# Self attention of a decoder layer: one vector operation ahead of another, and the output weights split in other steps

**Profile.** How to read it: one execution, slowest core, us unless ns; L and a number is a source line. 1 busy time by engine, 2 the same in 40 slices (tenths; PEclk the granted TensorE clock), 3 DMA queues, 4 the chain that set the end, 5 groups by cost and what they waited for, 6 DMA issues and landing times. The chain is left out here.

```text
span 1419.8 us, 24596 instructions
## 1 busy us (share of the span) xinstructions
PE 1312.8 (92%) x7941; PEld 711.9 (50%) x7941; DVE 1025.0 (72%) x1966; ACT 810.5 (57%) x1464; POOL 371.0 (26%) x605
## 2 busy tenths in 40 slices
PE   7988999999999999998788999999879999999974
PEld 4444444444444444443344555555446556666751
DVE  5847777777777777778788787888777565666636
ACT  5437666666666666667556575665744444555522
POOL 5402020101111110102367464654336000000042
PEclk9999999999999999999999999999989999999987
DMA  9627676767675757597353533534675865667641
GB/s 254 179 67 147 121 148 111 155 112 149 114 149 111 150 108 153 106 184 139 86 119 66 133 77 70 135 69 99 101 214 207 290 181 171 220 224 240 231 128 61
DMA packets 447644, 205.13 MB, mean 144 GB/s; under 512 B 396864, under 2 KB 411200, under 8 KB 447552
## 3 DMA queue, kind: packets, MB, share of 16 engines
q1 hardware_dynamic: 444416, 195.62, 58.4%
q0 software_dynamic: 2560, 8.39, 1.8%
q10 hardware_dynamic: 576, 0.00, 0.0%
HBM read 87.38 MB, written 16.45 MB: 73 GB/s over the span
## 5 line engine op out<-in xcount | busy, mean ns | idle before, releaser
L1616 DVE SCALAR_TENSOR_TENSOR X<-xa_SC,xa_rs,X 128x1024 f16<-128x1024 f32 x128 | 164.4, 1284 | 98.5 <-issue 97.8
L1416 ACT ACTIVATE X<-xa_SC,xa_rs 128x1024 f16<-128x1024 f32 x128 | 147.1, 1149 | 110.4 <-POOL xa_rs L1063 110.4
L1270 PE MATMUL xa_psS<-xa_KT,xa_QT 128*128 128x512 f16 x768 | 186.4, 379 | 6.0 <-DVE xa_mn L1658 4.6
L1282 PE MATMUL att_psO<-wide,xa_V 128*128 128x512 f16 x768 | 172.6, 381 | 8.0 <-DMA wide<-X 8.0
L1063 POOL TENSOR_SCALAR xa_rs<-xa_rc,flag 128x1 f32<-128x1 f32 x128 | 34.2, 267 | 517.7 <-DVE xa_rc L1609 517.7
L1658 DVE CUSTOM_DVE_ANT_0 xa_SC<-xa_psS,maskb 128x1024 f32<-128x1024 f32 x128 | 155.0, 1211 | 5.3 <-PE xa_psS L1270 3.1
L1438 ACT ACTIVATE xa_SC<-xa_SC,xa_mn 128x1024 f32<-128x1024 f32 x128 | 145.5, 1136 | 14.3 <-DVE xa_mn L1658 14.2
L1282 PEld LDWEIGHTS att_psO<-wide,xa_V 128*128 128x128 f16 x768 | 74.3, 98 | 102.5 <-issue 16.9
L1270 PEld LDWEIGHTS xa_psS<-xa_KT,xa_QT 128*128 128x128 f16 x768 | 73.4, 98 | 90.6 <-DVE xa_mn L1658 9.4
L1438 ACT ACTIVATE sa_SC<-sa_SC,sa_mn 128x128 f32<-128x128 f32 (+3 forms) x128 | 71.4, 558 | 70.1 <-DVE sa_mn L1658 69.9
L2160 PE MATMUL rmoe_psU<-rmoe_XGT,W 128*128 128x352 f16 (+6 forms) x768 | 108.9, 291 | 2.2 <-issue 2.2
(11 more groups left out here) (326 smaller groups left out, 2301.7 us busy)
## 6 DMA issues: line engine op xcount, KB each, us to landing
first<-in_L_ffn_w_dram SPq DMA_DIRECT2D x12, 2048.0 KB
W2raw<-in_L_ffn_w_dram SPq DMA_DIRECT2D x8, 2048.0 KB, 9.2
expert_rows_dram<-zeros SPq DMA_DIRECT2D x10, 512.0 KB, 5.1
xa_WPraw<-in_L_xattn_Wq_dram SPq DMA_DIRECT2D x8, 512.0 KB, 11.7
xa_WOraw<-in_L_xattn_Wo_dram SPq DMA_DIRECT2D x8, 512.0 KB, 4.7
first<-in_L_ffn_wq_dram SPq DMA_DIRECT2D x4, 1024.0 KB, 7.6
first<-in_L_ffn_wo_dram SPq DMA_DIRECT2D x4, 1024.0 KB, 5.6
first<-in_L_ffn_w_dram SPq DMA_DIRECT2D x8, 512.0 KB, 4.9
```

Of the source, the lines that this page charges most:

```text
L1270: last = nc.tensor.matmul(psS[j % NSC][:, c:c + cw], QT[b][:, hq, g, t * P:(t + 1) * P], KT[b][:, hk, c:c + cw], start=(q == 0), stop=(q = ...
L1282: last = nc.tensor.matmul(psO[:, c:], V[b][:, hv, blk, :], PT[g % NPT][:, blk, hp, c:], start=(blk + q == 0), stop=(blk == NBLK - 1 and q ...
L1416: nc.scalar.activation(PN[j % NPN][:, 0:w // P, 0, :], by_block(SC[j % NSC], w), ACT.Identity, scale=rs[:, j % 4:j % 4 + 1]).then_inc(norm ...
L1616: nc.vector.scalar_tensor_tensor(out=PN[j % NPN][:, 0:w // P, 1, :], in0=by_block(SC[j % NSC], w), scalar=rs[:, j % 4:j % 4 + 1], in1=PN[j ...
```

**Old kernel.**

- time, median of 3 runs: 1408.0 us (1406.62 to 1409.16)
- span of the profiled execution: 1419.8 us
- busy in the span: PE, DVE, ACT, POOL: 1312.8 us (92%), 1025.0 (72%), 810.5 (57%), 371.0 (26%)
- self attention, 860 to 935 us: PE, DVE, ACT, POOL busy of 75 us: 72.12, 60.61, 47.33, 39.62; granted PE clock 1.00

**Task.**

```python
q = apply_rope((x @ wq).reshape(b, s, H, HD), cos, sin)
k = apply_rope((x @ wk).reshape(b, s, KV, HD), cos, sin)
v = (x @ wv).reshape(b, s, KV, HD)
# k and v repeated for the 4 query heads that share them
scores = jnp.einsum('bqhd,bkhd->bhqk', q, k) / np.sqrt(HD)
scores = jnp.where(causal[None, None], scores, jnp.finfo(scores.dtype).min)
probs = jax.nn.softmax(scores, axis=-1)
out = jnp.einsum('bhqk,bkhd->bqhd', probs, v).reshape(b, s, H * HD)
return out @ wo
```

**Patch.** In self attention, DVE's operations of a step change places: the low half of a head's output comes ahead of the projection's or output's work (`jobs`) of the step before, in place of behind it. In cross attention, which is not causal, nothing changes, since its `LAG` is 0. The four quarters of the output weights are split in steps 0, 1, 2 and 5 of an odd half, in place of 0, 1, 2 and 3; the choice of steps is shared by ACT (high) and POOL (low).

```diff
+        wo_steps = (0, 1, 2, 5) if causal else tuple(range(NWO))
+
         def step_pieces(kv, b, j, last_kv):
             i = j - first_piece
             if b == 0 and not last_kv and 0 <= i < NWP:
                 return "wp", i, kv * NWP + WP0 + i
-            if b == 1 and j < NWO:
-                return "wo", j, kv * NWO + j
+            if b == 1 and j in wo_steps:
+                i = wo_steps.index(j)
+                return "wo", i, kv * NWO + i
             return None
...
                         split_low(n - LOW_LAG, m % NS, step_of(m, last)[1])
-                    jobs(h, b, j - LAG, first, last, 0)
+                    if not causal:
+                        jobs(h, b, j, first, last, 0)
                     if not causal and j < NS:
                         reciprocal(n, j)
                     m = j - TAIL - VLAG
...
                         nc.vector.scalar_tensor_tensor(out=OT[mb][:, 1, mg, :], in0=psO[:, :], scalar=1.0 / PSCALE,
                                                        in1=OT[mb][:, 0, mg, :], op0=ALU.mult,
                                                        op1=ALU.subtract).then_inc(o_lo, 1)
+                    if causal:
+                        jobs(h, b, j - LAG, first, last, 0)
                     jobs(h, b, j, first, last, 1)
```

**Estimate beforehand.** The prediction took PE to set the pace where the change acts. Its sum was 1408.0 - 8.8 + 0.5 = 1399.7 us, put at 1400.0 for possible new waits on DVE, with a range of 1396.5 to 1405.0 us.

**Outcome.** The edit saved 0.55% of the run time.

The changed kernel took 1399.8 us (median of 5 runs, 1397.4 to 1402.2) against 1408.3 us for the kernel before in runs beside it: a ratio of 0.9945, 95% interval 0.9929 to 0.9961, or 8.5 us less.

The account below looks back on a forecast made before the run.

Parts of the forecast that it names:

- All six waits vanish, 8.8 us: PE's waits at six halves' first output product, step 9, vanish with the low half ahead of the rope products: 8.8 us.
- The rope products come 0.7 us later, which costs nothing: On DVE, rope products come 0.7 us later at no cost, their results being wanted only when the next half begins.
- Freeing POOL in step 3 is off PE's path: Moving the fourth quarter of the weights frees 1.16 us of POOL in step 3, off PE's path.
- The quarter comes close to its deadline: Moving the fourth quarter of the weights brings it close to its deadline in step 9; no size given.
- The forecast's way of ending slower: Fourth quarter too late in four odd halves: 12 us more waiting, about 3 given back, some 1417 us; slower 0.05.
- Half a microsecond lost in the last half: At the last half's first output product, the later quarter, behind ACT's copy of the head's output, may add 0.5 us.
- Some of the gain may turn into new waits on DVE: New waits on DVE may take some of the gain, so 1400.0 us was forecast in place of the sum, 1399.7.

**Why the prediction was right, and which of its steps were not.**

The main cause of the 8.5 us: PE, the engine that paces self attention, waited once in each of six halves, 8.8 us together, for the low half of the fourth head's output, which DVE held back behind three rope products that PE was not waiting for. With the low half first, all six waits are gone, and the stretch from the first half's delayed `values` to the last half's is 8.9 us shorter, 250.33 against 259.25 us. With the order alone, and the weights split as before, the kernel took 1399.7 us, as the whole change did (1399.8); with the order turned in one step only, the one of the fourth head, 1397.9 us.

- "All six waits vanish, 8.8 us" was right: the list of PE's waits in that stretch had 6.4 and 2.4 us at the output product before, and no such line after. PE is nearly back to back there, so the gain went through to the experts, which began 7.9 us earlier in the trace. That the stretch is 8.9 us shorter, although a wait of 0.7 us is new, is not all of it waiting time: PE was busy 246.00 us in it before and 245.11 after, with 1560 matmuls each time, and why is not shown.
- "The rope products come 0.7 us later, which costs nothing" was right: no wait of PE for a rope product appeared between 772 and 992 us.
- "Freeing POOL in step 3 is off PE's path" was wrong. Before, a rope product on DVE waited about 1.05 us for POOL in each odd half (3.2 us in three), and the low half stood behind that rope product. With the fourth quarter moved and the order left as it was, the odd halves' waits fell from 5.6 to 2.1 us and the stretch by 3.9 us, though the time, 1406.2 against 1407.9 us, can't be told from no change. It did not spoil the sum, because both parts of the change shorten the same waits: with the order alone DVE still waited 1.04 us for POOL, and no wait of PE at an output product was left. So the gains don't add up: in the stretch the order alone gave 8.0 us, the quarter alone 3.9, both together 8.9.
- "The quarter comes close to its deadline" was right: it ends 0.3 to 0.4 us before the product in three odd halves, and misses it in the last half. The forecast's way of ending slower was that the quarter comes too late in all four odd halves, about 3 us more waiting in each than before and some 1417 us. With the quarter one step later it did come too late, and that kernel took 1417.6 us, but the sizes were not those: PE waited 2.95 to 3.44 us in each in all, 12.6 us together, where it had waited 1.8 to 1.9 us in three of them before and 2.85 in the last, 8.5 us together. That is some 4 us more and not 12, and the even halves give back 3.2. So the median lies at 1417 us by luck: the one execution traced took 1409.2 us, and where the others, at a lower granted clock, lost more is open.
- "Half a microsecond lost in the last half" was right: from the last half's `values` to its first output product 6.77 us passed against 6.46 before, with the product now waiting 1.7 us for the quarter, and 6.44 with the order changed and the weights split as before. Behind it the traces differ by another 0.7 us: from the first transpose that opens the experts to the first expert product it took 13.46 us against 12.72, as about one group of four transposes more ran at a granted clock of 0.50. That this is a cost of the change is not shown: in the traces of the four other kernels the same distance was 12.0 to 13.2 us.
- "Some of the gain may turn into new waits on DVE" did not happen on DVE. A small one came on POOL: PE waits 0.7 us for the split of the next projection's weights, at 912 us of the trace, where it had not waited before. That wait stands in the traces of all four kernels with the new order (0.6 to 0.7 us) and in neither of the two with the old one.

The Trainium skill, Perfetto Trace Analysis, section Identifying Performance Opportunities, has the reader look for gaps on the most contended engine, find what updates the semaphore it waits for, and make that come sooner. This case's trace agrees: PE was busy 72.12 of 75 us in the steady part of self attention before, which looks full, and the gaps at the first output product, one of 0.6 to 1.9 us in every 41 us or so, were all its waits there.

**What to carry to other kernels.**

When the engine that sets the pace has one gap that repeats, look at what the engine it waits for did just before: if that was work with a later deadline, changing the order of two operations can take the whole gap, at no cost in work. Then look at each operation's deadline in steps of the schedule, since work put off by one step too many can cost more than the order had gained: here the margin was 0.3 us, a step lasts about 2.6 us (41 us over 16), and with the quarter one step later the kernel took 1417.6 us, against 1407.9 before either part of the change. Two remedies of the same wait are not added up: try each alone.

**What the runs showed of the hardware.**

- The granted clock after an idle time of PE was not the same from one place to the next: behind a wait of 2.95 us the product took 4.23 us at a clock of 0.75, behind one of 3.10 us it took 2.76 us at 1.00. The last half's `values`, behind a wait of 3.15 us, took 1.79 us in the kernel before and 3.00 us after; in the four other kernels, behind waits of 3.16 to 3.19 us, they took 2.68 to 3.36. A gap that is only moved can thus change its price by more than a microsecond.
- With the fourth quarter moved and the order left as it was, the traced stretch was 3.9 us shorter, while the median moved by 1.7 us, within its uncertainty (ratio 0.9973 to 1.0003); the traced execution was the fastest of that kernel's ten, 1403.3 us. A difference of a few us is better read from the distance between two events of a trace than from the median; but one trace is still one execution.
